# Two node projections of a GNN kernel written as straight programs with deeper buffering

## The edit

The function for both projections is replaced by one for each, written out over the 25 groups without a hardware loop. The input has four buffers of a group, the normalised nodes three (four in the second projection), the rows for the table three, the transposed tiles six, and both PSUM arrays four banks. TensorE transposes tile T and then multiplies tile T-3. VectorE handles in one round the scaling of group r-1, the statistics of group r and the copies out of PSUM of group r-2; in the second projection the elu of group r-1, the mean of group r and the copies of group r-2. The 4 columns of the right attention vector are no longer copied tile by tile out of PSUM, but once a group out of the row. In the second projection ScalarE takes every other row copy. GpSimd no longer waits for each store before the next instruction. Each input group comes with one DMA in place of two. Lines of the old function are mostly left out.

```diff
@@ -666,190 +666,339 @@
     return acc[:, bass.ds(tile * ROW, n * ROW)].rearrange("p (k h d) -> p k h d", h=H, d=HW)
...
+def groups_of(S):
+    return [(tile, min(G4, S.NT - tile)) for tile in range(0, S.NT, G4)]
+def project_features(nc, S, K, M, x, Waug, er3):
+    NT, XS, HS, RS, TS = S.NT, 4, 3, 3, 6
+    groups = groups_of(S)
+    group_of = [g for g, (tile, n) in enumerate(groups) for _ in range(n)]
     with ExitStack() as ctx:
...
+        sb, ps, sem = allocators(nc, ctx, "project1", M.context)
+        xin = sb("xin", [P, XS, G4, F])
...
+        h = sb("h", [P, HS, G4, F])
+        hT = sb("hT", [P, TS, F])
+        row = sb("row", [P, RS, G4, ROW + H])
         er = sb("er", [P, NT, H])
         rest = sb("rest", [P, NT, H])
...
+        psT = ps("psT", [P, 4, 512])
+        psF = ps("psF", [P, 4, 512])
...
+            for g, (tile, n) in enumerate(groups):
+                if g >= XS:
+                    before, m = groups[g - XS]
+                    sp.wait_ge(h_up, before + m)
+                full = n if tile + n < NT else n - 1
+                sp.dma_start(xin[:, g % XS, 0:full, :], tiles_of(x, tile, full)).then_inc(loaded[g % XS], 16)
+                if full < n:
                     sp.wait_ge(cleared, 1)
...
+                    sp.dma_start(xin[0:S.LAST, g % XS, full, :], x[(NT - 1) * P:(NT - 1) * P + S.LAST, :]).then_inc(loaded[g % XS], 16)
         @block.gpsimd
         def _(pool):
...
+            for g, (tile, n) in enumerate(groups):
+                hold(pool, kept, tile + n, passed)
+                pool.dma_start(tiles_of(M.table, tile, n), row[:, g % RS, 0:n, 0:ROW]).then_inc(stored[g % RS], 16)
+            for p in range(RS):
+                pool.wait_ge(stored[p], len(range(p, len(groups), RS)) * 16)
         @block.tensor
         def _(pe):
...
+            def turn(T):
+                g = group_of[T]
+                pe.wait_ge(h_up, T + 1)
+                if T >= 4:
+                    pe.wait_ge(hT_up, T - 3)
                 for c in range(2):
...
+                    mm = pe.transpose(psT[:, T % 4, c * P:c * P + P], h[:, g % HS, T - groups[g][0], c * P:c * P + P], K.ident[:, :])
+                mm.then_inc(turned, 1)
+            def product(T):
+                pe.wait_ge(hT_up, T + 1)
+                if T >= 4:
+                    pe.wait_ge(kept, T - 3)
+                for c in range(2):
+                    mm = pe.matmul(psF[:, T % 4, 0:ROW + H], hT[:, T % TS, c * P:c * P + P], Waug[:, c, :], start=(c == 0), stop=(c == 1))
                 mm.then_inc(products, 1)
...
+            for T in range(NT + 3):
+                if T < NT:
+                    turn(T)
+                if T >= 3:
+                    product(T - 3)
         @block.scalar
         def _(act):
...
+            def sqrt(g):
+                tile, n = groups[g]
+                act.wait_ge(moments, g + 1)
+                act.activation(dev[:, g % 2, 0:n], mv[:, g % 2, 0:n, 1], ACT.Sqrt, bias=K.eps[:, 0:1]).then_inc(devs, 1)
+            def relu(T):
+                g = group_of[T]
+                k = T - groups[g][0]
+                if k == 0:
                     act.wait_ge(scales, g + 1)
...
+                    if g >= HS:
+                        before, m = groups[g - HS]
+                        act.wait_ge(turned, before + m)
+                act.activation(h[:, g % HS, k, :], xin[:, g % XS, k, :], ACT.Relu, bias=shift[:, g % 2, k:k + 1],
+                               scale=scale[:, g % 2, k:k + 1]).then_inc(h_up, 1)
+            def copy(T):
+                act.wait_ge(turned, T + 1)
+                if T >= TS:
+                    act.wait_ge(products, T - TS + 1)
+                act.activation(hT[:, T % TS, :], psT[:, T % 4, 0:F], ACT.Copy).then_inc(hT_up, 1)
+            sqrt(0)
+            for g, (tile, n) in enumerate(groups):
                 for k in range(n):
...
+                    relu(tile + k)
+                    if tile + k >= 2:
+                        copy(tile + k - 2)
+                if g + 1 < len(groups):
+                    sqrt(g + 1)
+            for T in range(NT - 2, NT):
+                copy(T)
         @block.vector
         def _(dve):
...
+            link = Linked(dve, linked)
+            def normal(g):
+                tile, n = groups[g]
+                partial = tile + n == NT
+                if partial:
+                    before, m = groups[g - XS]
+                    dve.wait_ge(h_up, before + m)
+                    dve.memset(xin[:, g % XS, n - 1, :], 0.0).then_inc(cleared, 1)
+                dve.wait_ge(loaded[g % XS], (g // XS) * 16 + (32 if partial else 16))
+                if g >= 2:
+                    dve.wait_ge(scales, g - 1)
                 for k in range(n):
...
+                    ins = dve.bn_stats(stats[:, g % 2, k, :], xin[:, g % XS, k, :])
                 link.run(ins)
...
+                if g >= 2:
+                    dve.wait_ge(devs, g - 1)
                 for k in range(n):
...
+                    ins = dve.bn_aggr(mv[:, g % 2, k, :], stats[:, g % 2, k, :])
                 ins.then_inc(moments, 1)
+            def scaling(g):
+                tile, n = groups[g]
                 dve.wait_ge(devs, g + 1)
                 dve.wait_ge(moments, g + 1)
...
+                if g >= 2:
+                    before, m = groups[g - 2]
+                    dve.wait_ge(h_up, before + m)
+                link.run(dve.reciprocal(scale[:, g % 2, 0:n], dev[:, g % 2, 0:n]))
+                dve.scalar_tensor_tensor(shift[:, g % 2, 0:n], mv[:, g % 2, 0:n, 0], -1.0, scale[:, g % 2, 0:n], ALU.mult, ALU.mult)\
                     .then_inc(scales, 1)
...
+            def keep(g):
+                tile, n = groups[g]
+                if g >= RS:
+                    dve.wait_ge(stored[g % RS], g // RS * 16)
+                for k in range(n):
+                    T = tile + k
+                    dve.wait_ge(products, T + 1)
+                    dve.tensor_copy(row[:, g % RS, k, :], psF[:, T % 4, 0:ROW + H]).then_inc(kept, 1)
+                dve.wait_ge(kept, tile + n)
+                return dve.tensor_copy(er[:, tile:tile + n, :], row[:, g % RS, 0:n, ROW:ROW + H])
+            for r in range(len(groups) + 2):
+                if 0 <= r - 1 < len(groups):
+                    scaling(r - 1)
+                if r < len(groups):
+                    normal(r)
+                if r >= 2:
+                    last = keep(r - 2)
+            link.run(last)
+            split_rows(dve, link, er, rest, er3)
+def split_rows(dve, link, er, rest, er3):
+    link.run(dve.tensor_copy(er3[:, :, 0, :], er[:, :, :]))
+    link.run(dve.tensor_tensor(rest[:, :, :], er[:, :, :], er3[:, :, 0, :], ALU.subtract))
+    link.run(dve.tensor_copy(er3[:, :, 1, :], rest[:, :, :]))
+    link.run(dve.tensor_tensor(er3[:, :, 2, :], rest[:, :, :], er3[:, :, 1, :], ALU.subtract))
+def project_means(nc, S, K, M, Waug, er3, acc):
+    NT, HS, LS, RS, TS = S.NT, 4, 3, 3, 6
+    groups = groups_of(S)
+    group_of = [g for g, (tile, n) in enumerate(groups) for _ in range(n)]
+    by_dve = lambda k: k % 2 == 0
+    upto = lambda T, mine: sum(by_dve(t - groups[group_of[t]][0]) == mine for t in range(T))
+    with ExitStack() as ctx:
+        sb, ps, sem = allocators(nc, ctx, "project2", M.context)
+        den = sb("den", [P, 2, G4, H])
+        low = sb("low", [P, LS, G4, F])
+        h = sb("h", [P, HS, G4, F])
+        hT = sb("hT", [P, TS, F])
+        row = sb("row", [P, RS, G4, ROW + H])
+        er = sb("er", [P, NT, H])
+        rest = sb("rest", [P, NT, H])
+        psT = ps("psT", [P, 4, 512])
+        psF = ps("psF", [P, 4, 512])
...
+            def output(g):
+                tile, n = groups[g]
+                hold(pool, h_up, g + 1, passed)
+                pool.dma_start(tiles_of(M.h2, tile, n), h[:, g % HS, 0:n, :]).then_inc(h_stored[g % HS], 16)
+            def table(g):
+                tile, n = groups[g]
+                pool.wait_ge(kept_act, upto(tile + n, False))
+                hold(pool, kept_dve, upto(tile + n, True), passed)
+                pool.dma_start(tiles_of(M.table, tile, n), row[:, g % RS, 0:n, 0:ROW]).then_inc(stored[g % RS], 16)
+            for r in range(len(groups) + 1):
+                if r < len(groups):
+                    output(r)
+                if r >= 1:
+                    table(r - 1)
+            for p in range(RS):
+                pool.wait_ge(stored[p], len(range(p, len(groups), RS)) * 16)
+            for p in range(HS):
+                pool.wait_ge(h_stored[p], len(range(p, len(groups), HS)) * 16)
+        @block.tensor
+        def _(pe):
+            def turn(T):
+                g = group_of[T]
+                pe.wait_ge(h_up, g + 1)
+                if T >= 4:
+                    pe.wait_ge(hT_up, T - 3)
+                for c in range(2):
+                    mm = pe.transpose(psT[:, T % 4, c * P:c * P + P], h[:, g % HS, T - groups[g][0], c * P:c * P + P], K.ident[:, :])
```

(108 more changed lines are left out.)

59 lines of the change are left out of this document (7 added, 52 removed).

## What the kernel has to compute

```python
def gat_conv(h, src, dst, W, al, ar, residual):
    N = h.shape[0]
    H, D = al.shape                       # 4, 64
    feat = (h @ W).reshape(N, H, D)       # the projection
    el = jnp.sum(feat * al, axis=-1)
    er = jnp.sum(feat * ar, axis=-1)
    e = jax.nn.leaky_relu(el[src] + er[dst], NEG_SLOPE)
    emax = jax.ops.segment_max(e, dst, num_segments=N)
    ex = jnp.exp(e - emax[dst])
    denom = jax.ops.segment_sum(ex, dst, num_segments=N)
    a = ex / denom[dst]
    rst = jax.ops.segment_sum(feat[src] * a[:, :, None], dst, num_segments=N)
    if residual:
        rst = rst + h.reshape(N, H, D)
    return jax.nn.elu(rst).reshape(N, H * D)

h = jnp.maximum(_layernorm(x, axis=-1), 0.0)      # ahead of projection 1
h = gat_conv(h, src, dst, W1, al1, ar1, residual=False)
h = gat_conv(h, src, dst, W2, al2, ar2, residual=True)
```

## Baseline

| what | value |
|---|---|
| time, median of 3 | 8646.88 us |
| the profiled execution's own time | 8637.02 us |
| its span | 8635.0 us |
| PE / VectorE / ScalarE / GpSimd busy | 77% / 68% / 50% / 62% |
| first projection, window 240 to 505 us: PE / VectorE / ScalarE busy | 155.31 / 98.92 / 87.61 us |
| second projection, window 2783 to 3012 us: PE / VectorE / ScalarE busy | 138.60 / 132.12 / 63.55 us |
| granted clock in the two windows, share of full speed | 0.80 / 0.86 |

### Its profile

How to read it: one execution, slowest core, us unless ns; L and a number is a source line. 1 busy time by engine, 2 the same in 40 slices (tenths; PEclk the granted TensorE clock), 3 DMA queues, 4 the chain that set the end, 5 groups by cost and what they waited for, 6 DMA issues and landing times. The chain is left out here.

```text
span 8635.0 us, 165030 instructions
## 1 busy us (share of the span) xinstructions
PE 6635.2 (77%) x31396; PEld 4652.1 (54%) x31397; DVE 5864.4 (68%) x17070; ACT 4302.4 (50%) x13957; POOL 5352.8 (62%) x5301
## 2 busy tenths in 40 slices
PE   0547877778786568888888886069999999999989
PEld 0334444444443445555555554057777777777778
DVE  4357777778786577777777777856666666666633
ACT  0335555555554257778877776523333333333322
POOL 1057777777776177777777776156666666666621
PEclk9767676766667878889888898589999999999999
DMA  3335555555554345555555555644444444444433
GB/s 60 93 105 152 151 154 152 149 151 157 152 152 131 117 134 152 155 153 155 156 154 153 155 156 157 193 123 123 120 123 123 121 122 123 122 121 123 123 109 110
DMA packets 783659, 1173.34 MB, mean 136 GB/s; under 512 B 455521, under 2 KB 545042, under 8 KB 781924
## 3 DMA queue, kind: packets, MB, share of 16 engines
q0 software_dynamic: 266736, 753.44, 31.2%
q1 hardware_dynamic: 516804, 419.48, 16.6%
q10 hardware_dynamic: 80, 0.02, 0.0%
HBM read 1032.44 MB, written 192.74 MB: 142 GB/s over the span
## 5 line engine op out<-in xcount | busy, mean ns | idle before, releaser
L1022 POOL DMA_INDIRECT attend_G<-table,attend_index x3392 | 3411.5, 1006 | 1186.9 <-issue 874.6
L1071 PE MATMUL attend_psP<-attend_G,attend_hot 128*128 128x260 f32 x6656 | 2614.0, 513 | 347.7 <-DVE all_acc L1278 116.9
L1164 ACT ACTIVATE attend_G<-attend_G 128x64 f32<-128x64 f32 x9984 | 2427.2, 336 | 6.8
L1565 POOL DMA_INDIRECT messages_G<-h,messages_index x1696 | 1786.8, 1054 | 853.6 <-PE messages_psP L1619 434.3
L1071 PEld LDWEIGHTS attend_psP<-attend_G,attend_hot 128*128 128x128 f32 x6656 | 1383.3, 239 | 968.7 <-DVE all_acc L1278 416.7
L1278 DVE TENSOR_TENSOR all_acc<-all_acc,attend_psP 128x260 f32 x3120 | 1308.5, 419 | 181.0 <-PE attend_psP L1071 69.2
L1611 PE MATMUL messages_psG<-messages_W,messages_hidden 128*128 128x256 f32 x4992 | 1252.3, 380 | 0.0
L1611 PEld LDWEIGHTS messages_psG<-messages_W,messages_hidden 128*128 128x128 f32 x4992 | 855.4, 191 | 163.8 <-issue 0.3
L1656 ACT ACTIVATE messages_gate<-messages_psG 128x512 f32<-128x512 f32 x624 | 372.6, 597 | 1057.3 <-PE messages_psG L1611 1055.1
L1619 PE MATMUL messages_psP<-messages_G,messages_hot 128*128 128x256 f32 x3328 | 866.2, 383 | 0.0
L1721 DVE TENSOR_TENSOR all_acc<-all_acc,messages_psP 128x256 f32 x1664 | 695.9, 418 | 247.5 <-DVE messages_G L1703 85.7
(11 more groups left out here) (244 smaller groups left out, 7875.1 us busy)
## 6 DMA issues: line engine op xcount, KB each, us to landing
attend_local_b<-local_row SPq DMA_DIRECT2D x212, 512.0 KB
attend_G<-table,attend_index POOLq DMA_INDIRECT x3392
gates<-attend_gate SPq DMA_DIRECT2D x106, 512.0 KB
messages_early<-gates SPq DMA_DIRECT2D x106, 512.0 KB
attr<-in_edge_attr_dram SPq DMA_DIRECT2D x104, 480.0 KB
messages_rbf<-attr SPq DMA_DIRECT2D x1272, 32.0 KB
messages_G<-h,messages_index POOLq DMA_INDIRECT x1696
table<-project_row POOLq DMA_DIRECT2D x48, 520.0 KB, 3.4
```

What stands on the lines that cost most here:

```text
L1022: pool.indirect_dma_start(G[:, p, u, :], None, M.table, bass.IndirectOffsetOnAxis(index[:, p, u:u + 1], 0))\
L1071: pe.matmul(psP[:, u % BANKS, 0:ROW], hot[:, p, u, :], G[:, p, u, :], start=True, stop=True).then_inc(summed, 1)
L1164: ins = act.activation(row, row, ACT.Copy, scale=G[:, p, u, h * HW + D:h * HW + HW])
L1565: pool.indirect_dma_start(G[:, p, u, :], None, M.h3, bass.IndirectOffsetOnAxis(index[:, p, u:u + 1], 0))\
```

## Measured

Run time went down by 2.5%.

The kernel after takes 8429.35 us, the median of four runs (8428.1 to 8438.46), against 8646.28 us before (four runs, 8644.71 to 8648.25). The ratio is 0.9751 with an interval of 0.9734 to 0.9768, so 217 us are gone. The profiled execution of the kernel after is the one at 8438.46 us.

A forecast was written before the change was run, and what follows sets the result against it. A chain going round once a group was taken to bound both projections, with no engine full. Savings of 123 and 80 us, some 203 us, less 10 us for filling and draining, gave 8452 us, range 8405 to 8510 us.

The forecast's parts named there:

- the ring: Both projections: statistics, square root, scaling, relu, transpose, copy, product, row copy, then next statistics; 10.2 and 9.4 us a group.
- its sum: Both projections: 25 x (10.3 - 5.4) = 123 us and 25 x (9.0 - 5.8) = 80 us, some 203 us saved.
- The forecast's way to a slower kernel: Both projections: unrolled programs make engines wait for instructions, 98 tiles each losing over 2 us; about 8690 us; slower, chance 0.02.
- The loop that is left: Both projections: VectorE copies group r-2 out behind three PE tiles of r-1, then scales or does elu; 5.4 and 5.8 us.
- PE's floor: Projections: the next floor, one tile's transpose and product every 1.11 us at the higher clock, 4.44 us a group.
- relief for VectorE: Second projection: VectorE's 5.3 us a group falls to about 4.4 us, through ScalarE's half of row copies and fewer small copies.
- filling and draining: Both projections: 10 us taken off the saving of some 203 us.
- The clock: Both projections: PE's denser work should hold the clock at or above 0.80 and 0.86.

## Afterwards

### Why the prediction was right

**What was forecast and measured.** The forecast was 8452 us, between 8405 and 8510 us; the kernel takes 8429.35 us against 8646.28 us.

**The mechanism held in the main.** The forecast said that the two projections alone change, and that they were bound by one chain of waits, a ring, that went round once for each group of tiles, and by no engine's amount of work. From the first scaling to the start of the attention stage the first projection fell from 272.9 to 138.5 us, the second from 232.1 to 150.4 us. That is 216.1 us, the whole difference of 217 us within the noise. The engines' work hardly changed: VectorE was busy 99 us in the first before and 93 us after.

**The main cause is the order of VectorE's instructions.** Before, VectorE took the statistics and the scaling of a group only behind the row copies of an earlier one, and in the first projection PE stood still for 4.25 us while they ran. The new order has the statistics of the next group done a round ahead, and in the second projection puts the elu that PE waits for ahead of the next mean. With this order alone taken back in the new kernel, the stages grow by 67.1 and 69.1 us and the kernel takes 8566.05 us; PE then waits 2.72 us in a round of the first projection, where it waited 0.57 us. These 136 us are the largest effect that any single part of the change showed.

**One link of the ring was another than forecast.** In the first projection before, the forecast led the ring from a group's relu through the transposes of the same group. The trace shows another path. When PE stopped at 351.64 us, 44 tiles had been through the relu and 42 had been transposed, so it had work; it could not go on because the last two transposed tiles, which filled both of its PSUM banks, had not been copied out. ScalarE's program had that copy behind the next group's first relu, which waits for the scaling:

```profile
PE project_psT L744 <- ACT project_hT L785: 66.3, 15, 4.6
```

These are PE's waits for that copy from 300 to 460 us: 66.3 us in 15 waits. So the orders of two engines closed the ring. The new program changes both, since ScalarE now copies a tile right behind the relu of the second tile after it, where it was the fourth.

**In the second projection it needs a second cause.** GpSimd used to wait for each store to land before it went on. With that wait put back alone, its two stores take 8.26 us a group and the second stage is 216.1 us in place of 150.4 us. With only the order put back it is 219.5 us. Before the change it was 232.1 us, so either alone brings back over three quarters of the loss, and the two losses (65.7 and 69.1 us) add up to more than the 81.7 us gained: there were two limits of about 8.3 us a group side by side, and only removing both shows. The forecast priced the order of work and didn't mention the stores, although it started from the round of the kernel before, which they helped to set; its sum came out because the change removes both, and that is luck. The Trainium skill, in "DMA: Bandwidth & Descriptors", section "Rules for kernel authors", advises to issue a DMA early and wait on its semaphore late; the trace agrees, with 65.7 us for the opposite in this stage.

**More buffers are not the cause.** With two buffers for the input, the normalised nodes, their low half and the rows, and two banks for the transposes, and the rest of the change, the kernel takes 8435.50 us and the stages 146.3 and 148.7 us. Straight code is a small part: the kernel before with only its loops written out takes 8625.12 us, and its stages are 12.4 and 2.7 us shorter. The forecast's way to a slower kernel, that straight programs starve each engine of instructions, didn't occur: PE's tiles come every 1.11 us in the straight programs too. Its price for it, 8690 us, doesn't follow from its own terms either: 98 tiles that each lose over 2 us in each of two projections are over 390 us, which from the forecast's own sum leads to some 8845 us.

**The loop that is left was sized well.** The forecast set the rounds at 5.4 and 5.8 us, above PE's floor of 4.44 us, since the scaling stands behind a row copy that stands behind PE. Measured are 5.19 and 5.53 us on average. With the scaling moved ahead of the last row copy, the round became 4.45 us and the stage 17.6 us shorter, which shows that this ring and no amount of work set it: 4.45 us is PE's floor. The forecast also counted half of the row copies moved to ScalarE as relief for VectorE in the second projection. That relief is worth nothing: with all four on VectorE the round was 5.41 us in place of 5.53 us. What it did not see is that the elu then stands behind ScalarE's last row copy, for which VectorE waits 1.18 us in each round.

**The mis-sized term is the ends.** The sum took 10 us off for filling and draining. By the traces the 24 rounds give 24 x (10.54 - 5.19) = 128 us and 24 x (8.56 - 5.53) = 73 us, against 123 and 80 us in the sum. The totals agree (201 and 203 us) since two errors cancel: the rounds before were 10.54 and 8.56 us on average and not 10.3 and 9.0 us. What remains is the ends: what follows the last scaling or reciprocal gets shorter too, from 19.9 to 14.0 us in the first and from 26.6 to 17.7 us in the second. So the ends brought 15 us instead of costing 10 us, and that is the miss of 23 us. In the second projection before, the last stores came late, each behind the landing of the one ahead (idle times of 2.46 and 3.35 us), and the attention stage starts only after them, at 3015.4 us:

```profile
3004.77 0.77 POOL L723 DMA_DIRECT2D table<-project_row  x1 [2.46 <-DMA h<-project_h]
3008.90 0.71 POOL L723 DMA_DIRECT2D table<-project_row  x1 [3.35 <-DMA table<-project_row]
```

**The clock.** The forecast only said that it would not fall. It rose. This is the first projection before (us, then busy us of PE, PEld, VectorE, ScalarE, GpSimd; granted clock, DMA share, GB/s):

```profile
243.50:508.90 265.40, 156.62 (x588) 119.92 (x588) 100.04 (x439) 87.31 (x220) 18.16 (x24) 0.81 0.28 93
```

After, the clock is 0.98 of full speed in the first projection (0.81 before) and 0.95 in the second (0.87 before). Before, the clock was at the lower of its two levels (1.2 in place of 2.4 GHz, 0.50 in the profile) from 356 to 358 us, just behind the gap of 4.25 us: the first product took 1.97 us, where later ones in the same round took 1.06 us at the full clock. PE was busy for 156.6 us with the same instructions that take 116.4 us now. So up to 40 us of that stage's gain came by way of the clock. The Trainium skill, in "TensorE: Matmul & The Clock Gate", section "HAM oscillation — how this bites in real kernels", describes a matmul loop that waits for a DMA in each turn and starts each turn at the lower clock; these rows agree, though here PE waits for ScalarE.

**What stays open.** In the first projection, the order put back accounts for 67.1 of the 134.4 us, straight code for 12.4, buffers for 7.8 and stores for 1.8 us when each is varied alone. Some 45 us are left for parts that were not varied alone: PE's look-ahead of three tiles in place of two, ScalarE's copies two tiles behind the relu in place of a whole group, and the small copies done once a group. The trace of before speaks for ScalarE's order, because its copy ends PE's wait, but no run puts that order back alone, so this share is not shown. With VectorE's old order and all the rest new the first stage is 205.6 us, and with the old program written straight 260.5 us; buffers and stores together make 11.1 us, so most of these 55 us belong to the parts that were not varied alone.

### What to carry to other kernels

When no engine is full, write down the order of each engine's instructions and look for the ring that goes round once for each group; what breaks it is moving an instruction that others wait for ahead of one that waits for them, and the same ring can then be shortened again by one more such move (5.23 to 4.45 us here). Read which engine's instruction ended the wait, and then what stands ahead of that instruction in its own program. Count every ring, and the stores too: two limits of nearly the same length hide each other, and breaking either alone brings little (12.6 and 16.0 us here, 81.7 us together). More buffers did not make up for an order or for stores that leave too slowly: here they were worth under 8 us.

### What the hardware showed that I had not expected

- A loop in place of straight code cost more than the 0.3 us at each second group: 12.4 us in the first projection (10.54 to 10.03 us a round), yet only 2.7 us in the second. Why they differ was not looked into.
- The granted clock went with PE's waits. Where PE waited 2.72 to 4.25 us at a stretch in the rounds shown, it was 0.81 to 0.90 of full speed over the projection; where it waited under 1 us, 0.95 to 0.98. But so long a wait was not needed: with buffers and stores both put back, PE's waits between 2690 and 2850 us were 2.6 us at the most, and the clock of that stage was 0.86.
